# A fused token-mixing and transformer tower on one core: the values of the later sequences gathered from memory, and no operands for a sequence that does not exist

## The chip, the core and the metric

The kernel runs on one core of one Trainium2 chip. The metric is the device time of one launch in microseconds (us). TensorE is called PE in the profile, VectorE DVE, ScalarE ACT, GpSimd POOL; SyncE (SP) only starts transfers here. "Span" is the time from the first to the last profiled instruction.

## What is computed

Four sequences of 512 tokens (values 0 to 255) go through three layers; all is float32. Cut to what matters:

```
e        = one_hot(idx, 256)                       # 512 x 256 a sequence
K        = (toeplitz @ e) @ Wk.T ;  Q = e @ Wq.T
h        = tril(Q @ K.T) @ (e @ Wv.T) + 0.001      # token layer; e @ Wv.T are the "values"
h        = h + attention(layernorm(h))             # 16 heads of 16, softmax, output projection
h        = h + ffn(layernorm(h))                   # 256 -> 1024 -> gelu -> 256, with a small product
                                                   # of 16 early tokens added to either weight
```

Since e is a one-hot matrix, row t of `e @ Wv.T` is row `idx[t]` of `Wv.T`.

## The kernel before, in words

Float32 operands are split in a high and a low part (`..._h`, `..._l`), and a product is three matmuls: high by high, high by low, low by high. ACT copies a PSUM bank to the high part, DVE subtracts to get the low one. A one-hot operand is exact and needs no low part.

**Operands of the token layer** of one sequence, called here the sequence's operands: the one-hots (`one_hotT` on DVE from the tokens along the free side, L586; the other layout on GpSimd, L403, or DVE, L590); the queries `qg_product` (L971: four groups of two matmuls, each copied by ACT, L428); the mix `mix_product` (L977: two chunks, each of eight matmuls, ACT high part L437, DVE low part `mix_low` L628); and the values `ev_product` (L993: four blocks of four matmuls of 256 columns, copied by ACT at L433 to the tile `ev_pool`, 256 float32 of the high and 256 of the low table for each token). Before, all five sequences get them: sequence 0 and 1 in the prologue, and the loop turn of sequence b makes those of b + 2 at its end. There is a fifth row of tokens (`B + 1`), a copy of the first; the turn b = 2 makes operands that no sequence uses.

**One loop turn** (`sequence(b, more)`, one function of the same name in each engine's program; `more` is false for the last) is: 16 attention steps of four heads' blocks; the products of the next sequence's token layer lie between them from step 10 (`ATT_STEP`) on; then output projection, layernorm, the feed-forward layer, and the end of the turn. Each step has four score blocks transposed (`scoresT_block`, L1155), each with an exponential on ACT (L509), the product of probabilities and values of the step before (`weigh_values`, L1166), and, in steps 0 to 9, one or two score blocks whose row maximum DVE takes (`scores_for_max`, L1077, and `max_of`, L704). 64 such blocks belong to a sequence; 21 of them (`LEAD`) are done before its turn, 16 of those beside the feed-forward layer or, for sequence 0, in the prologue. The other 43 are spread over steps 0 to 9: five a step in steps 0 to 2, then four. PE may be at most three blocks ahead of the DVE.

**The end of turn b** on PE, in this order: the last feed-forward products, `qk_product(2)`, the turned maxima (L1084), the turned sums (L1412), `qk_product(3)` (L1058), the queries of chunk 0, `LOW_SUM` (L1431, which waits for DVE's `low2_low`, L906), the score block `FFN_MAX` (number 20), queries and mix of the rest, the values, and then step 0 of the next turn. On DVE: `one_hotT` twice, `max_low` (L709), `low2_low` (L906), `qk_low(2)` (L688), the maximum of block 20, `qk_low(3)`, the two output sums (L935), `mix_low` twice, and then the maxima of block 21 and on.

**Queues.** An engine works its program in order. SP starts nearly all transfers in one order: weights; the tokens of sequence 1 (L262); then for each sequence the stacks of queries and keys (`k_rows`, `q_rows`: six transfers of 128 KB for each of four head groups, L273 and L282) and the maxima (L290, 8 KB). The stacks of groups 0 to 2 are started ahead of a turn, then the output of sequence b (L322). PE waits for a group's stack at its first score block (number 16 g). GpSimd waits before a turn for the output transfers (`h_free`) and then adds the output bias (L385).

The fillers (`keep_busy`, L1090) are matmuls whose result nobody reads.

Of the kernel before, what the change touches and what calls it, by code (L numbers as in the profile page):

```python
# [49 lines left out]
def tower_kernel(nc, A):  # L50
    ctx = ExitStack()
    with ctx:
# [33 lines left out]
        idx_col = sb("idx_col", [P, (B + 1) * NT])  # L86
        idx_now = sb("idx_now", [P, NT])
# [79 lines left out]
        QG, EV, MIX = (0, 1, 0, 1), (0, 1, 6, 7), (2, 3)  # L167
        ATT_FIRST, TOK_FIRST, EV_FIRST, MIX_FIRST = (4, 5, 6, 7), (0, 1), (0, 1, 0, 1), (0, 1)
# [24 lines left out]
        idx_in = sem("idx_in")  # L193
        cols_in = sem("cols_in")
# [39 lines left out]
        def _(sp):  # L234
# [27 lines left out]
            sp.dma_start(idx_row, A["idx"][1].partition_broadcast(P)).then_inc(idx_in, 16)  # L262
            sp.wait_ge(stacks_set, 2)
# [40 lines left out]
            def sequence(b, more):  # L304
# [10 lines left out]
                if more:  # L315
                    wait("pv_done", STEPS)
                    sp.dma_start(idx_row, A["idx"][b + 2].partition_broadcast(P)).then_inc(idx_in, 16)
                    first_stacks(seq_waits(sp, b, 1))
# [11 lines left out]
        def _(pool):  # L330
# [46 lines left out]
            pool.wait_ge(ffn_l, 4)  # L377

            def sequence(b, more):

                wait = seq_waits(pool, b)
                pool.wait_ge(h_free, b * 64 + 1)
# [11 lines left out]
                for i in range(NT):  # L394
                    if more and i == NT - 1:
# [15 lines left out]
        def _(act):  # L411
# [11 lines left out]

            def tok_queries(wait):
                for j in range(ND):
                    for part in range(2):
                        wait("qg_sum", 2 * j + part + 1)
                        act.activation(qgT[part][:, j, :], bank[QG[2 * j + part]], ACT.Copy).then_inc(S["qg_made"], 1)  # L428

            def tok_values(wait, banks=EV):  # L430
# [36 lines left out]
            for j in range(ND):  # L467
                mix_high(first, j)
# [20 lines left out]
            tok_values(seq_waits(act, 0, 1), EV_FIRST)  # L489
# [7 lines left out]
            def sequence(b, more):  # L497
# [86 lines left out]
        def _(dve):  # L584
# [129 lines left out]
            for j in range(ND):  # L714
                mix_low(first, j)
# [42 lines left out]
            def sequence(b, more):  # L758
# [113 lines left out]
                if more:  # L872
# [49 lines left out]
                if more:  # L922
                    dve.wait_ge(idx_in, b * 16 + 48)
                    for j in range(ND):
                        one_hotT(j)
                    max_low(wait_next, 0)
# [568 lines left out]
```

## Time and profile before

| | us |
|---|---|
| median of 3 runs | 494.06 (493.67 to 494.55) |
| the profiled execution's own time | 494.4 |
| its span | 492.6 |
| PE busy | 471.5 |
| DVE busy | 335.5 |
| ACT busy | 275.5 |
| POOL busy | 62.6 |
| mean granted clock of PE | 0.991 |

In a timeline row the first number is the start in us from the span's start, the second the time from the first start to the last end of the merged instructions, then engine, line, operation, output and input tile, shapes (partitions x elements) and count; in brackets stands how long the engine was idle before it and who ended that. `128*128` is a weight block on PE. Names that share memory are shown by the pool: the queries show as `xT`, the mix as `tokT`, one-hots and masked products as `hot`, the token values as `ev_pool`.

### The profile page before, as it was taken

To read this page: it belongs to the slowest core of one execution; us is meant where nothing else is said; L and a number is where in the kernel's file an instruction comes from. 1 tells how busy PE (TensorE), PEld (TensorE's weight loads), DVE (VectorE), ACT (ScalarE), POOL (GpSimd) and SP (SyncE) were. 2 spreads that over 40 slices of the span, in tenths; PEclk is the share of its full clock that TensorE was granted. 3 is DMA by queue.
4 is the path that set the end of the run, shared out by engine and by line. 5 is a ranking of instruction groups with operands and counts; after the bars stand their busy time and mean duration, and the time that the engine had idled before them with its cause. 6 is when DMAs were issued, how large, how long until landed. Compare 5 with 4: busy or idle time off the path is not lost.

```text
span 492.6 us, 7241 instructions
## 1 busy us (share of the span) xinstructions
PE 471.5 (96%) x2665; PEld 330.3 (67%) x2665; DVE 335.5 (68%) x727; ACT 275.5 (56%) x502; POOL 62.6 (13%) x88
## 2 busy tenths in 40 slices
PE   4989899999999999999999999999999999998995
PEld 3877545575878855576878855566878855535685
DVE  3674977745877887745877887745877987715624
ACT  6566347675354377675353377675353377684441
POOL 3119000000300320001300320001300320001200
PEclk9999979999999999999999999999999999999999
DMA  7509024000450244000350244000350144000001
GB/s 213 204 13 116 24 43 67 1 3 23 72 57 0 38 74 67 1 3 23 69 61 1 36 74 65 3 1 23 68 62 1 33 77 65 3 1 2 0 1 43
DMA packets 14850, 21.32 MB, mean 43 GB/s; under 512 B 3168, under 2 KB 7136, under 8 KB 14816
## 3 DMA queue, kind: packets, MB, share of 16 engines
q1 hardware_dynamic: 14528, 20.61, 23.8%
q8 instruction: 21, 0.34, 0.3%
q10 hardware_dynamic: 288, 0.26, 0.2%
q14 instruction: 13, 0.11, 0.1%
HBM read 5.92 MB, written 2.10 MB: 16 GB/s over the span
## 4 chain that ended last, share of the span: by engine, by line
PE 87%; DVE 7%; ACT 3%; DMA 1%; issue 1%; SPq 0%; DVEq 0%; POOL 0%
PE bank L1155 13%; PE bank L1166 13%; PE bank L1077 11%; PE bank L1350 10%; PE bank L1339 10%; PE bank L953 8%; PE bank L1058 5%; DVE row_max L704 4%; PE bank L977 3%; PE bank L1254 2%; PE bank L971 2%; PE bank L993 2%; PE bank L1182 1%; PE bank L1041 1%; PE bank L1345 1%; PE bank L1321 1%
## 5 line engine op out<-in xcount | busy, mean ns | idle before, releaser
L704 DVE TENSOR_REDUCE row_max<-bank 128x1 f32<-128x512 f32 x256 | 163.3, 684 | 49.1 <-PE bank L1077 47.9
L509 ACT ACTIVATE probs<-bank 128x512 f32<-128x512 f32 x256 | 138.4, 603 | 71.5 <-PE bank L1155 70.9
L1077 PE MATMUL bank<-k_stack,q_stack 80*128 80x512 f32 x256 | 106.1, 421 | 1.9 <-DVE row_max L704 1.0
L1155 PE MATMUL bank<-q_stack,k_stack 98*128 98x512 f32 x256 | 100.7, 432 | 0.5 <-ACT probs L509 0.2
L1155 PEld LDWEIGHTS bank<-q_stack,k_stack 98*128 98x128 f32 x256 | 46.0, 191 | 58.9 <-ACT probs L509 35.4
L1166 PE MATMUL bank<-probs,v_ext 128*32 128x512 f32 x512 | 69.1, 612 | 0.7 <-ACT probs L509 0.7
L1077 PEld LDWEIGHTS bank<-k_stack,q_stack 80*128 80x128 f32 x256 | 48.8, 192 | 23.6 <-DVE row_max L704 15.3
L1350 PE MATMUL bank<-w_h,hot 128*128 128x272 f32 x256 | 57.1, 289 | 0.0
L1350 PEld LDWEIGHTS bank<-w_h,hot 128*128 128x128 f32 x256 | 43.6, 189 | 1.2 <-ACT hot L547 0.9
L365 POOL TENSOR_TENSOR rstd<-var_eps,minus_half 128x2 f32<-128x2 f32 x16 | 11.5, 721 | 252.9 <-DVE var_eps L655 252.9
L1350 PE MATMUL bank<-w_l,hot 128*128 128x272 f32 x128 | 36.9, 288 | 0.0
L553 ACT ACTIVATE probs<-bank,b_col 128x512 f32<-128x512 f32 x32 | 21.8, 681 | 25.9 <-PE bank L1345 25.9
L547 ACT ACTIVATE hot<-probs 128x512 fp32r<-128x512 f32 x32 | 20.3, 635 | 21.3 <-PE bank L1350 20.8
L881 DVE TENSOR_TENSOR hot<-probs,hot 128x512 fp32r<-128x512 f32 x32 | 21.9, 684 | 12.6 <-PE bank L1350 11.5
L452 ACT ACTIVATE qk_h<-bank,qk_bias 128x512 fp32r<-128x512 f32 x16 | 10.9, 688 | 27.4 <-PE bank L1058 27.4
L1350 PEld LDWEIGHTS bank<-w_l,hot 128*128 128x128 f32 x128 | 24.2, 189 | 2.1
L399 POOL TENSOR_TENSOR h<-h,b_row 128x256 f32<-128x256 f32 x16 | 11.9, 766 | 103.2 <-PE bank L1350 89.9
L1339 PE MATMUL bank<-xT_h,w_h 128*128 128x512 f32 x64 | 22.0, 419 | 2.6 <-ACT xT_h L446 1.4
L1166 PEld LDWEIGHTS bank<-probs,v_ext 128*32 128x32 f32 x512 | 10.1, 108 | 18.1 <-issue 11.6
L1339 PE MATMUL bank<-xT_h,w_l 128*128 128x512 f32 x64 | 22.1, 395 | 0.0
L682 DVE TENSOR_TENSOR xT_l<-bank,xT_h 128x512 fp32r<-128x512 f32 (+1 forms) x20 | 11.3, 580 | 15.8 <-ACT xT_h L446 15.7
L1339 PE MATMUL bank<-xT_l,w_h 128*128 128x512 f32 x64 | 19.4, 394 | 0.0
(178 smaller groups left out, 767.1 us busy)
## 6 DMA issues: line engine op xcount, KB each, us to landing
k_stack<-qk_h SPq DMA_DIRECT2D x32, 128.0 KB, 3.9
q_stack<-qk_h SPq DMA_DIRECT2D x32, 128.0 KB, 4.9
k_stack<-qk_l SPq DMA_DIRECT2D x16, 128.0 KB, 4.4
q_stack<-qk_l SPq DMA_DIRECT2D x16, 128.0 KB, 5.3
out_dram<-h SPq DMA_DIRECT2D x14, 128.0 KB, 4.0
probs<-in_idx_dram SPq DMA_DIRECT2D x5, 256.0 KB, 3.2
probs<-in_wqkvT_dram SPq DMA_DIRECT2D x1, 768.0 KB, 7.6
probs<-in_w2T_dram SPq DMA_DIRECT2D x1, 768.0 KB, 8.6
```

The costliest lines, as they stand in the source:

```text
L509: act.activation(probs_ring[:, s % PROBS, i, :], bank[scoresT_bank(n)], ACT.Exp, scale=float(HD) ** -0.5).then_inc(S["exped"], 1)
L547: act.activation(hidT[0][:, k % RING_H, :], gelu[:, k % GELUS, :], ACT.Copy).then_inc(S["hid_h"], 1)
L553: act.activation(gelu[:, k % GELUS, :], bank[UP[k % 3]], ACT.Gelu, bias=b1_col[:, k:k + 1])\
L704: dve.reduce_max(row_max[:, g % 2, at:at + 1], bank[max_bank(n, first)], axis=AX.X)\
L881: dve.tensor_tensor(hidT[1][:, k % RING_L, :], gelu[:, k % GELUS, :], f32(hidT[0][:, k % RING_H, :]), ALU.subtract).then_inc(S["hid_l"], 1)
L953: last = pe.matmul(out, lhs(a, k), rhs(c, k), start=(n == 0), stop=(n == len(passes) - 1))
L1058: last = pe.matmul(bank[QK[n]], wqkvT[a][:, k, P * f:P * (f + 1)], tokT[c][:, k, :], start=(k == 0 and a == 0 and c == 0), stop=(k == ND - ...
L1077: pe.matmul(bank[max_bank(n, first)], q_stack[0:80, g % SLOTS, at + P * i:at + P * (i + 1)], k_stack[0:80, g % SLOTS, at:at + T], start=Tr ...
L1155: pe.matmul(bank[scoresT_bank(n)], k_stack[0:STK, g % SLOTS, T * i + P * kb:T * i + P * (kb + 1)], q_stack[0:STK, g % SLOTS, T * i:T * (i ...
L1166: last = pe.matmul(bank[6][VW * i:VW * (i + 1), :], v_ext[:, kb, GH * g + i, :], probs_ring[:, s % PROBS, i, :], start=(kb == 0), stop=(kb ...
L1339: pe.matmul(bank[UP[k % 3]], w1[a][:, j, P * k:P * (k + 1)], xT[c][:, j, :], start=(n == 0), stop=False)
L1350: last = pe.matmul(bank[SUM[i]][:, 0:WX], hidT[a][:, k % (RING_H, RING_L)[a], P * i:P * (i + 1)], w2[c][:, k, :], start=(k == 0 and n == 0 ...
```

## The change

1. **Values by gather.** The split table of Wv.T (256 rows of 512 float32: high part, low part) is written once to memory (`value_rows`, two transfers of 256 KB on SP), and the tokens are loaded a second time in plain order, one element of 4 bytes at a time (2560 elements). GpSimd then gathers the values of sequence b + 1 into `ev_pool` at the start of turn b: four indirect transfers, each of 128 rows of 2 KB. PE waits for them in step 12. The products `ev_product`, their ACT copies and their banks go for all sequences but the first.
2. **No operands for sequence 4.** The turn b = 2 leaves out the tokens' transfer, one-hots, queries, mix and their copies. On PE six fillers stand in their place.
3. **Order at the end of a turn.** Chunk 0 of the mix now comes before the queries of chunk 1, in bank 2, the second chunk in bank 6; the waits of step 0 are spread accordingly. In the turn b = 2 the first output sum on DVE moves ahead of `qk_low(2)`.
4. **Prologue.** Without the values, two of the places between the first score blocks get one filler of 512 columns each.

```diff
@@ SP, prologue
             sp.dma_start(idx_row, A["idx"][1].partition_broadcast(P)).then_inc(idx_in, 16)
+            sp.wait_ge(idx_ready, 1)
+            sp.dma_start(idx_col_i[:, :], bass.AP(A["idx"].tensor, 0, [[1, P], [P, (B + 1) * NT]]),
+                         allow_slow_non_contiguous=True).then_inc(cols_in, 16)
+            sp.wait_ge(split_h, 2)
+            sp.wait_ge(split_l, ND + 2)
+            for part in range(2):
+                sp.dma_start(value_rows[:, D * part:D * (part + 1)].rearrange("(k p) n -> p k n", p=P),
+                             f32(wvT[part][:, :, :])).then_inc(rows_out, 16)
             sp.wait_ge(stacks_set, 2)
@@ GpSimd
+            def gather_values(b):
+                for i in range(NT):
+                    pool.indirect_dma_start(f32(ev_pool[:, 2 * D * i:2 * D * (i + 1)]), None, value_rows,
+                                            bass.IndirectOffsetOnAxis(ap=idx_col_i[:, b * NT + i:b * NT + i + 1], axis=0))\
+                        .then_inc(ev_in, 16)
             def sequence(b, more):
                 wait = seq_waits(pool, b)
+                if more:
+                    if b:
+                        seq_waits(pool, b, -1)("low_sum", 2)
+                    else:
+                        wait("tok_sum", 2)
+                    gather_values(b + 1)
                 pool.wait_ge(h_free, b * 64 + 1)
...
-                if more:
+                if b + 2 < B:
                     for i in range(NT):
                         pool.tensor_scalar(onehot[:, i, :], iota_free[:, :], idx_now[:, i:i + 1],
@@ ACT, end of a turn
-                    tok_queries(seq_waits(act, b, 2))
-                    for j in range(ND):
-                        mix_high(seq_waits(act, b, 2), j)
-                    tok_values(seq_waits(act, b, 2))
+                if b + 2 < B:
+                    wait_later = seq_waits(act, b, 2)
+                    tok_query(wait_later, 0)
+                    mix_high(wait_later, 0)
+                    tok_query(wait_later, 1)
+                    mix_high(wait_later, 1)
@@ DVE, end of a turn
-                if more:
+                if b + 2 < B:
                     dve.wait_ge(idx_in, b * 16 + 48)
                     for j in range(ND):
                         one_hotT(j)
+                if more:
                     max_low(wait_next, 0)
                     low2_low(0, slice(0, T))
+                if b + 2 == B:
+                    add_low(0)
+                if more:
                     qk_low(wait_next, 2)
                     max_of(wait_next, FFN_MAX)
                     qk_low(wait_next, 3)
+                for half in range(1 if b + 2 == B else 0, 2):
+                    add_low(half)
@@ PE, prologue
-            for i in range(ND):
-                ev_product(second, i, EV_FIRST)
...
-                if n in (2, 4):
-                    second("ev_made", n // 2)
-                    ev_product(second, n // 2 + 1, EV_FIRST)
-                elif n in (7, 8, 10, 11):
+                if n in (7, 8, 10, 11):
@@ PE, attention steps
                         if (s, i) == (ATT_STEP + 2, 3):
+                            pe.wait_ge(ev_in, 64 * (b + 1))
                             for n in (0, 1):
                                 tok_product(wait_next, n, TOK)
...
-                        if s == 0 and i < 2:
-                            wait_next("ev_made", i + 1)
+                        if more and s == 0 and i < 2:
+                            wait_next("qg_made", i + 3)
+                            if b:
+                                wait_last("out_made", i + 1)
                         if (s, i) == (0, 2):
                             wait("qk_l", 3)
+                            if more:
+                                wait_next("mix_l", 1)
+                        if more and (s, i) == (1, 0):
+                            wait_next("mix_l", ND)
...
                         scoresT_block(s, i)
-                        if (s, i) == (0, 0):
-                            wait_next("mix_l", ND)
+                        if not more and s == 0 and i < 2:
+                            wait_last("out_made", i + 1)
@@ PE, end of a turn
                     scores_for_max(b, 1, FFN_MAX)
-                    qg_product(wait_later, 1, 0)
+                if more and not later:
+                    keep_busy(6, 6)
+                if later:
                     wait_next("qk_l", 3)
                     mix_product(wait_later, 0)
-                    qg_product(wait_later, 1, 1)
-                    wait_next("qk_l", 4)
+                    for part in range(2):
+                        qg_product(wait_later, 1, part)
                     mix_product(wait_later, 1)
-                    for i in range(NT):
-                        if i == NT - 1:
-                            wait("out_made", 2)
-                        ev_product(wait_later, i)
```

(`later` is `b + 2 < B`; it also guards the queries of chunk 0.)

## Rows read from the trace of the kernel before

**Rows 1.** The page: busy time of PE and DVE, and PE's granted clock in 40 slices.
```profile
PE 471.5 (96%) x2665; PEld 330.3 (67%) x2665; DVE 335.5 (68%) x727; ACT 275.5 (56%) x502; POOL 62.6 (13%) x88
PEclk9999979999999999999999999999999999999999
```

**Rows 2.** Timeline, end of turn 0, all engines.
```profile
165.16 3.88 POOL L403 TENSOR_SCALAR hot<-iota_free,idx_now 128x256 fp32r<-128x256 f32 x4
...
168.87 0.39 PE L1077 MATMUL bank<-k_stack,q_stack 80*128 80x512 f32 x1
...
172.00 1.33 ACT L437 ACTIVATE tokT_h<-bank 128x512 fp32r<-128x512 f32 x2
172.02 0.58 SPq L282 DMA_DIRECT2D q_stack<-qk_l  x1
...
172.52 0.46 PE L993 MATMUL bank<-wvT_h,hot 128*128 128x256 f32 x2
172.62 1.43 DVE L628 TENSOR_TENSOR tokT_l<-bank,tokT_h 128x512 fp32r<-128x512 f32 x2 [0.78 <-ACT tokT_h L437]
...
174.47 0.40 PE L1155 MATMUL bank<-q_stack,k_stack 98*128 98x512 f32 x1
...
175.21 6.07 DVE L704 TENSOR_REDUCE row_max<-bank 128x1 f32<-128x512 f32 x10 [1.16 <-PE bank L1077]
...
178.10 2.81 POOL L385 TENSOR_TENSOR h<-tok,out_bias 128x256 f32<-128x256 f32 x4 [9.07 <-DMA out_dram<-h]
```

**Rows 3.** Timeline of PE and then DVE, turn 1, steps 1 to 4.
```profile
179.98 1.06 PE L1166 MATMUL bank<-probs,v_ext 128*32 128x512 f32 x8
180.97 0.50 PE L1155 MATMUL bank<-q_stack,k_stack 98*128 98x512 f32 x1
...
181.78 0.40 PE L1077 MATMUL bank<-k_stack,q_stack 80*128 80x512 f32 x1
...
185.28 2.48 DVE L704 TENSOR_REDUCE row_max<-bank 128x1 f32<-128x512 f32 x4 [0.27 <-PE bank L1077]
188.35 2.48 DVE L704 TENSOR_REDUCE row_max<-bank 128x1 f32<-128x512 f32 x4 [0.58 <-PE bank L1077]
```

**Rows 4.** Timeline, end of turn 2, whose operands nobody uses.
```profile
389.25 0.68 DVE L906 TENSOR_TENSOR ev_pool<-bank,ev_pool 32x512 fp32r<-32x512 f32 x1
...
389.49 0.63 PE L971 MATMUL bank<-hot,g_mat_h 128*128 128x512 f32 x2
...
389.88 0.59 SPq L290 DMA_DIRECT2D q_stack<-neg_max_l  x1
...
391.94 0.74 DVE L688 SCALAR_TENSOR_TENSOR qk_l<-bank,qk_bias,qk_h 128x512 fp32r<-128x512 f32 x1
...
392.60 1.28 DVE L935 TENSOR_TENSOR h<-bank,h 128x512 f32<-128x512 f32 x2
...
396.51 0.40 PE L1155 MATMUL bank<-q_stack,k_stack 98*128 98x512 f32 x1
...
397.25 6.07 DVE L704 TENSOR_REDUCE row_max<-bank 128x1 f32<-128x512 f32 x10 [1.16 <-PE bank L1077]
```

**Rows 5.** Timeline, prologue: values of sequence 1, first score blocks and maxima.
```profile
43.63 0.51 PE L993 MATMUL bank<-wvT_h,hot 128*128 128x256 f32 x2 [0.20 <-ACT xT_h L428]
...
44.70 0.39 PE L1077 MATMUL bank<-k_stack,q_stack 80*128 80x512 f32 x1
...
45.13 7.50 DVE L704 TENSOR_REDUCE row_max<-bank 128x1 f32<-128x512 f32 x12 [6.08 <-PE bank L1077]
...
52.80 2.48 DVE L704 TENSOR_REDUCE row_max<-bank 128x1 f32<-128x512 f32 x4 [0.18 <-PE bank L1077]
```

**Rows 6.** Transfers, us from issue to landing: issued at 38.5, then in 168 to 182.
```profile
q_stack<-qk_l SPq DMA_DIRECT2D x1, 128.0 KB, 5.7
...
q_stack<-qk_l SPq DMA_DIRECT2D x1, 128.0 KB, 4.9
```

**Rows 7.** The page: transfers of the whole run (packets, MB, share of 16 engines).
```profile
q1 hardware_dynamic: 14528, 20.61, 23.8%
```

**Rows 8.** The same for 183 to 186.5, and GB/s in 40 slices of 16 to 34.
```profile
q1 hardware_dynamic: 32, 0.01, 1.0%
...
GB/s 423 437 432 419 414 396 323 269 141 109 46 18 0 0 0 0 0 0 0 0 36 0 0 0 0 0 0 0 0 0 0 0 0 0 0 0 0 0 0 0
```

**Rows 9.** Windows of PE: stretch, busy, clock, DMA share, GB/s.
```profile
58.00:60.00 2.00, 1.45 (x6) 1.00 0.46 127
...
64.00:65.00 1.00, 1.00 (x3) 0.50 1.06 121
...
70.00:71.00 1.00, 1.00 (x5) 0.64 0.00 0
```

More of the change, by code:

```diff
@@ L394, in sequence @@
                 for i in range(NT):
-                    if more and i == NT - 1:
+                    if b + 2 < B and i == NT - 1:
                         wait("idx_taken", NT)
@@ L421, in _, with tok_query, tok_values @@
                 act.activation(g_mat[0][:, j, :], bank[j][:, 0:D], ACT.Copy).then_inc(g_split_h, 1)
+            def tok_query(wait, j):
+                for part in range(2):
+                    wait("qg_sum", 2 * j + part + 1)
+                    act.activation(qgT[part][:, j, :], bank[QG[2 * j + part]], ACT.Copy).then_inc(S["qg_made"], 1)
             def tok_queries(wait):
                 for j in range(ND):
[L426 to L430, printed above, removed]
+                    tok_query(wait, j)
+            def tok_values(wait, banks):
                 for i in range(NT):
@@ L467, in _ @@
             for j in range(ND):
-                mix_high(first, j)
+                mix_high(first, j, MIX_ZERO)
             tok_values(first, EV_ZERO)
@@ L714, in _ @@
             for j in range(ND):
-                mix_low(first, j)
+                mix_low(first, j, MIX_ZERO)
             weight_low(3)
@@ L921, in sequence, with add_low @@
                         low2_low(n, cols)
[L922 to L926, printed above, removed]
-                    low2_low(0, slice(0, T))
-                    qk_low(wait_next, 2)
-                    max_of(wait_next, FFN_MAX)
-                    qk_low(wait_next, 3)
-                for half in range(2):
+                def add_low(half):
                     wait("sum_added", 2 * half + 2)
@@ L936, in sequence @@
                         .then_inc(S["out_made"], 1)
+                if b + 2 < B:
+                    dve.wait_ge(idx_in, b * 16 + 48)
+                    for j in range(ND):
+                        one_hotT(j)
                 if more:
+                    max_low(wait_next, 0)
+                    low2_low(0, slice(0, T))
+                if b + 2 == B:
+                    add_low(0)
+                if more:
+                    qk_low(wait_next, 2)
+                    max_of(wait_next, FFN_MAX)
+                    qk_low(wait_next, 3)
+                for half in range(1 if b + 2 == B else 0, 2):
+                    add_low(half)
+                if b + 2 < B:
                     for j in range(ND):
@@ L986, in mix_product, with ev_product @@
                     mix_part(wait, j, part, banks)
-            def ev_product(wait, i, banks=EV):
+            def ev_product(wait, i, banks):
                 if i < ND:
@@ L1024, in _ @@
             for j in range(ND):
-                mix_product(first, j)
+                mix_product(first, j, MIX_ZERO)
             for i in range(NT):
@@ L1124, in _ @@
                         second("hot_made", NT)
-                        second("ev_made", ND + j + 1)
+                        second("qg_made", ND + j + 1)
                     mix_part(second, j, part, MIX_FIRST)
@@ L1142, in sequence @@
             def sequence(b, more):
-                wait, wait_next = seq_waits(pe, b), seq_waits(pe, b, 1)
+                wait, wait_next, wait_last = (seq_waits(pe, b, ahead) for ahead in (0, 1, -1))
                 def scoresT_block(s, i):
```

19 lines of the change are left out of this document (14 added, 5 removed).

## The prediction, made before the changed kernel ran

> **What bounds the kernel now.** I read the page first: PE is busy 96% of the span, DVE 68% [rows 1], so what leaves PE's path should show in the time, unless another engine holds the same place. Then the timeline of the end of a turn, because that is where the edits lie. PE is gapless from the last feed-forward products to step 0. The value products start at 172.52 and the first `scoresT` block of the next turn at 174.47, so they take 1.95 us of PE alone [rows 2]. From step 0 on another engine leads: DVE's maxima run without a gap from 175.21 (ten in 6.07 us, 0.607 each), and PE, at most three blocks ahead, waits for them [rows 2]. In steps 0 and 1 PE has 8 `scoresT` and 10 score blocks of 0.235 us (starts in the timeline follow at that distance, as 174.47, 174.70) and 1.0 us of `weigh_values` (179.98 to 180.97) [rows 2, 3], 5.2 us in all, but takes from 174.47 to 180.97, 6.5 us. So steps 0 and 1 are DVE's, with 1.3 us of slack on PE. Afterwards DVE shows idle time ahead of each run of four (0.27, 0.58 us) that ends with PE [rows 3]: PE leads. **The start of DVE's run of maxima, not that of PE's step 0, therefore sets when step 2 begins**, and each edit is priced by how much earlier that run starts.
>
> **Turns 0 and 1 (operands of sequences 2 and 3).** Removed: 16 matmuls, 1.95 us of PE, and four ACT copies behind them. The new order puts the mix of chunk 0 where the queries of chunk 1 were. It needs all one-hots, which GpSimd ends at 165.16 + 3.88 = 169.04; PE is through with block 20 at 168.87 + 0.24 = 169.11 [rows 2]. So at most 0.1 to 0.2 us of waiting. The same products follow (3.4 us) and step 0 could start at about 172.6. But DVE must do `mix_low` of chunk 1, the last product in both orders: ACT's copies ended at 173.33, DVE's two subtractions at 172.62 + 1.43 = 174.05 [rows 2]. In the new order they end at 174.05 to 174.25, and the first score block of the turn (about 172.9) has long been there. So the run of maxima starts at 174.15 instead of 175.21: **1.0 us a turn, 2.0 for both** (bounds: 0 if DVE's run is held by something late, 1.75 each if PE's gain came through whole). The wait of block 23 and on is by maxima, as before; the new waits of step 0 (queries copied by about 172.4, both output sums at about 171.9) end earlier than PE arrives.
>
> **Turn 2.** All operands go: on PE from 389.49 to 396.51, 7.0 us less `LOW_SUM` and block 20 (0.7 us) which stay [rows 4]. Again DVE decides. Its chain in the new order: `low2_low` ends at 389.93 (ACT's copy ahead of it is unchanged, so dropping the one-hots before it brings under 0.1) [rows 4]; `LOW_SUM` on PE about 0.5, to 390.4; then first output sum 0.64, `qk_low(2)` 0.74, the maximum of block 20 0.61, `qk_low(3)` 0.74, second output sum 0.64 (0.64 is half of 1.28) [rows 4]: 393.75. Then the run of maxima, which before began at 397.25 [rows 4]: **3.5 us earlier**. PE does `LOW_SUM`, block 20 and six fillers (1.4 us) and reaches step 0 at 392.0; the maxima of group 0, started at 389.88 + 0.59 by SP, are in place by then at the landing time of 1 to 2 us that so small a transfer leaves; step 0 has score block 22 behind the second output sum (393.75). From there PE has 4.5 us of work to step 2, DVE's run allows it at 403.0 - 3.5 = 399.5, so DVE holds it still. Bounds: 2.1 if the fillers and a late start of maxima both cost, 4.4 if DVE overlaps more.
>
> **Prologue.** Two of the four value blocks stand before the first score block, 43.63 to 44.70 [rows 5]. That block needs the stacks of group 0; the last of their transfers is issued at 38.5 and lands 5.7 us later, at 44.2 [rows 6]. So 0.35 us, not 1.07. The other two values (0.47 each) become fillers (0.235), another 0.5 of PE; but the 16 maxima end at 52.80 + 2.48 = 55.28 after starting at 45.13 [rows 5], 10.15 us against 16 x 0.62 = 9.9 at the least, so only 0.2 of it counts. **Together 0.5 us** (0 to 0.8).
>
> **What is added.** (a) The gathers. The trace has no indirect transfer and none from GpSimd. For issuing one: from SP's 0.58 us a transfer to twice GpSimd's 0.97 for a one-hot [rows 2], 2.3 to 7.8 us for four; I take 4. GpSimd waits 9.07 us for the output transfers at just that place [rows 2], so this is hidden, and the values are needed only in step 12, some 37 us on (12 steps of 3.07 us, the distance of DVE's runs at 185.28 and 188.35 [rows 3]). Cost 0. In the prologue the same holds: nothing that GpSimd does behind the gathers is asked for before step 12. (b) Their bytes: 4 x 128 packets of 2 KB, 32 for each of 16 DMA engines. At 420 GB/s, as in the weight loads [rows 8], 1 MB takes 2.5 us; at the 121 GB/s of the stacks [rows 9], 8.7. They run beside the stack transfers of group 2, whose last is issued at 172.02 and lands 4.9 us later [rows 2, 6], at 176.9; PE needs them for block 32, at 181.78 [rows 3], in the new kernel 180.8. So there are 3.9 us of cover: 0 at the fast rate; at the slow one, if all of it goes ahead, 4.8 us late. Loads from memory are nearest to the gathers, so I take 0.
>
> The Trainium skill, "DMA: Bandwidth & Descriptors", section "Queues, rings and completion order", says that each DMA engine takes turns between the queues at packet granularity. By that rule the stacks wait for at most as many packets as they have themselves, which leaves the 0 above and makes the full 4.8 us unlikely.
>
> (c) The second load of the tokens: 2560 elements of 4 bytes, 160 for each DMA engine. It is issued at about 14, served behind the weights at about 19 (the rate falls to nothing at 16 + 12 x 0.45 = 21) [rows 8], and the table's two stores, 1.2 to 4 us, and the first stacks (36) are behind it on the same queue. A packet of the whole run takes 0.238 x 492.6 x 16 / 14528 = 0.129 us [rows 7]; one of 512 bytes 0.010 x 3.5 x 16 / 32 = 0.018 us [rows 8]. So the load takes 2.8 to 20.6 us; small packets are the nearer row, and I take about 8. It ends at 29, with the stores at 32: hidden, by 4 us. (d) PE's six fillers are in the sum of turn 2.
>
> The skill, same page, section "Rules for kernel authors", states of a non-contiguous last dimension that it lowers to one descriptor per element. That speaks against this load and is the rule behind rival 3.
>
> **Sum.** 494.4 - 2.0 - 3.5 - 0.5 = 488.4 for the profiled execution (span 492.6 plus 1.8 around it). It lies 0.3 above the median of 494.06, so the median becomes **488.1 us**.
>
> **Rivals.**
> 1. *The gathers delay the stacks.* For: the DMA engines are fully busy then (share 1.06 in such a stretch [rows 9]). Against: 3.9 us of cover. With 1.3 us of stall in each of turns 1 and 2: 490.7.
> 2. *The clock.* PE's granted clock falls to its lower level, 1.2 GHz, once: 0.50 from 64 on, and 0.64 in 70 to 71, after the ends of the prologue in which PE was busy for 1.45 of 2 us [rows 9]. That stretch of nearly 7 us costs some 2.8 us. If the change shifts it away: 485.3. If the thinner start of turn 3 brings a second one: 490.9. There PE has work for about 80% of steps 0 and 1, as in the turns before, which kept the upper level; so the first is as likely as the second.
> 3. *Slower: the tokens' load holds up the first stacks.* The place is SP's queue before 36 us. It begins to cost when load and stores end after 35.8, at (35.8 - 21 - 2.5)/160 = 0.077 us a packet; it takes the whole gain of 6 us at 42.3, at 0.118 us; at the 0.129 us of the mean packet and 4 us of stores it ends at 45.6: 9.8 - 5.5 = 4.3 slower, 498.4. Against: the small-packet row is a seventh of that.
> 4. *The gain does not come through*: DVE's run is held by some other wait in turns 0 to 2, and only PE's removed work in turn 2 beyond it counts: 491.5.
>
> **Numbers.** Forecast 0.64; rival 1 0.11; clock better 0.07; second clock stretch 0.07; rival 3 0.06 (two thirds of it slower); rival 4 0.05. The range 485.4 to 490.9 holds the forecast's own spread (487.0 to 489.3), most of rivals 1 and 2, and leaves out rivals 3 and 4. What a measurement can tell from no change is 0.2%, 1.0 us: faster than 493.1 has 0.93, within 0.02, slower 0.05.
>
> **What would show it.** In the profile after: L993 with 8 + 8 matmuls; the gap from block 20 to step 0 about 3.6 us in turns 0 and 1 and under 2 in turn 2; the run of maxima starting about 5.3 us after block 20 (6.3 before) in turns 0 and 1 and under 4 in turn 2; DVE and not PE or a transfer as the last wait of steps 0 and 1; the first score block at 44.3 to 44.4. PE idle before block 32 with a transfer as releaser would show rival 1, a first score block after 45 rival 3, another 0.5 in the row of clocks rival 2. The prediction is wrong if the run of maxima starts on time and the turn still isn't shorter by as much.

## The result, and the profile after

The changed kernel takes **488.15 us**, median of 9 runs (485.76 to 491.39), against 494.06 (491.72 to 496.97, 9 runs) of the kernel before. The ratio is 0.9893, 95% interval 0.9865 to 0.9922. The profiled execution is 488.15 us with a span of 486.3; before, 494.4 and 492.6.

The page after: busy time by engine, PE's granted clock in 40 slices, the queues (packets, MB, share of 16 engines), and one group of DMA issues (count, KB each, median us to landing).

```profile
PE 461.3 (95%) x2585; PEld 319.6 (66%) x2585; DVE 331.9 (68%) x719; ACT 263.8 (54%) x480; POOL 70.7 (15%) x96
...
PEclk9989999999999999999999999999999999999999
...
q1 hardware_dynamic: 17504, 20.88, 23.6%
q0 software_dynamic: 960, 3.15, 2.8%
...
out_dram<-h SPq DMA_DIRECT2D x14, 128.0 KB, 6.3
```

PE has 80 matmuls less than in [rows 1] and 10.2 us less busy time, but the span is only 6.3 shorter: PE now waits more. A queue of its own (q0) appears for the gathers. The one 1.2 GHz stretch of this execution lies in the slice of 24 to 36 us; in [rows 1] it is in that of 62 to 74.

The end of turn 0 after, which answers to [rows 2]. Columns as there: start, duration, engine, line, operation, output and input; in brackets the idle time before and who ended it.

```profile
165.38 0.48 PE L1102 MATMUL bank<-tokT_h,wqkvT_h 128*128 128x512 f32 x1
...
168.28 0.39 PE L1121 MATMUL bank<-k_stack,q_stack 80*128 80x512 f32 x1
...
168.73 1.10 POOL L399 DMA_INDIRECT ev_pool<-value_rows,idx_col_i  x1 [0.28 <-PE bank L1479]
...
172.09 0.45 PE L1194 MATMUL bank<-q_stack,k_stack 98*128 98x512 f32 x1
...
172.64 0.95 POOL L399 DMA_INDIRECT ev_pool<-value_rows,idx_col_i  x1 [0.30 <-issue]
172.92 0.69 DVE L664 TENSOR_TENSOR tokT_l<-bank,tokT_h 128x512 fp32r<-128x512 f32 x1 [1.08 <-ACT tokT_h L472]
...
173.53 6.06 DVE L740 TENSOR_REDUCE row_max<-bank 128x1 f32<-128x512 f32 x10
...
174.27 1.09 PE L1121 MATMUL bank<-k_stack,q_stack 80*128 80x512 f32 x2 [0.32 <-DVE row_max L740]
...
179.28 0.50 PE L1194 MATMUL bank<-q_stack,k_stack 98*128 98x512 f32 x1
...
181.48 2.81 POOL L417 TENSOR_TENSOR h<-tok,out_bias 128x256 f32<-128x256 f32 x4 [7.90 <-DMA out_dram<-h]
```

Read it from block 20 (168.28). Step 0 begins 3.81 us later; before, it was 5.60 (168.87 to 174.47), so PE arrives 1.79 us earlier. The run of maxima begins 5.25 us behind block 20 and follows `mix_low` without a gap; before, 6.34. Step 2 (179.28) comes 11.00 behind block 20; before, 12.10 (180.97). PE's first waits in steps 0 and 1 are ended by DVE's maxima. The four gathers take GpSimd 0.95 to 1.10 us each, and it then waits for the output transfers as before [rows 2]; its additions start at 181.48, not 178.10. The value products are left in the prologue alone, 8 + 8 matmuls.

The end of turn 2 after, which answers to [rows 4]:

```profile
385.14 0.48 PE L1102 MATMUL bank<-tokT_h,wqkvT_h 128*128 128x512 f32 x1
...
387.69 0.39 PE L1121 MATMUL bank<-k_stack,q_stack 80*128 80x512 f32 x1
387.72 0.69 DVE L962 TENSOR_TENSOR h<-bank,h 128x512 f32<-128x512 f32 x1 [0.73 <-PE bank L1479]
387.91 1.54 PE L1134 MATMUL bank<-toep_h 128*128 128x512 f32 x6
388.33 0.74 DVE L724 SCALAR_TENSOR_TENSOR qk_l<-bank,qk_bias,qk_h 128x512 fp32r<-128x512 f32 x1
...
390.24 0.68 DVE L962 TENSOR_TENSOR h<-bank,h 128x512 f32<-128x512 f32 x1
390.84 6.15 DVE L740 TENSOR_REDUCE row_max<-bank 128x1 f32<-128x512 f32 x10
...
390.98 0.50 PE L1121 MATMUL bank<-k_stack,q_stack 80*128 80x512 f32 x1 [0.81 <-DVE h L962]
...
396.68 0.50 PE L1194 MATMUL bank<-q_stack,k_stack 98*128 98x512 f32 x1
```

DVE idles 0.73 us for `LOW_SUM` (387.72) and then works without a gap: output sum, `qk_low(2)`, block 20, `qk_low(3)`, output sum, and the run of maxima from 390.84. PE waits 0.81 us for the second output sum.

**One measure for all kernels.** From here on, a *stage* is the time from the first matmul of the turn's last query and key product (165.38 above) to the first `scoresT` block of step 2 (179.28). Its ends lie outside everything the change touches. For turns 0 and 2 both ends are in the two fences above; before, they are these (turn 0 ends at the 180.97 of [rows 3]):

```profile
165.98 0.48 PE L1058 MATMUL bank<-tokT_h,wqkvT_h 128*128 128x512 f32 x1
...
388.02 0.48 PE L1058 MATMUL bank<-tokT_h,wqkvT_h 128*128 128x512 f32 x1
...
403.00 0.50 PE L1155 MATMUL bank<-q_stack,k_stack 98*128 98x512 f32 x1
```

| us | turn 0 | turn 1 | turn 2 |
|---|---|---|---|
| before | 14.99 | 14.98 | 14.98 |
| after | 13.90 | 13.89 | 11.54 |
| gain | 1.09 | 1.09 | 3.44 |

That is 5.62 us. The span is 6.3 shorter. From step 2 of turn 0 to the next stage it is 96.03 us after and 96.75 before: that is the end of the old kernel's low clock, which ran to 70.7 [rows 9]. Up to step 2 of turn 0 nothing was gained in these two executions (69.35 and 69.23).

### The profile page after: what moved, and what is told of

Read it like the earlier page. It is cut to its first block, busy times and chain, and to the rows that moved or that the text cites. A ratio compares the mean times of both kernels' runs of the same rounds, so it can differ in the third digit from the quotient of the medians.

```text
span 486.3 us, 7067 instructions
## 1 busy us (share of the span) xinstructions
PE 461.3 (95%) x2585; PEld 319.6 (66%) x2585; DVE 331.9 (68%) x719; ACT 263.8 (54%) x480; POOL 70.7 (15%) x96
## 4 chain that ended last, share of the span: by engine, by line
PE 82%; DVE 9%; ACT 3%; DMA 2%; issue 1%; SPq 1%; DVEq 0%; POOL 0%; ACTq 0%
PE bank L1205 13%; PE bank L1194 13%; PE bank L1121 11%; PE bank L1397 10%; PE bank L1386 10%; PE bank L997 8%; DVE row_max L740 5%; PE bank L1102 4%; PE bank L1301 2%; PE bank L1021 2%; PE bank L1015 2%; PE bank L1221 1%; PE bank L1085 1%; DMA idx_col_i<-in_idx_cols_dram 1%; DMA q_stack<-qk_l 1%
## 5 line engine op out<-in xcount | busy, mean ns | idle before, releaser
L1194 PE MATMUL bank<-q_stack,k_stack 98*128 98x512 f32 x256 | 99.3, 426 | 0.5 <-ACT probs L543 0.2
L417 POOL TENSOR_TENSOR h<-tok,out_bias 128x256 f32<-128x256 f32 x16 | 11.2, 731 | 57.6 <-DMA out_dram<-h 57.6
```

What stands on the lines that cost most here:

```text
L1194: pe.matmul(bank[scoresT_bank(n)], k_stack[0:STK, g % SLOTS, T * i + P * kb:T * i + P * (kb + 1)], q_stack[0:STK, g % SLOTS, T * i:T * (i ...
```

## The experiments

Each profile gives the stages, which repeat to 0.03 us between kernels that share the code. The medians don't: they move by 2 us or more, which the later runs explain in part.

**The changed kernel again.**

> The changed kernel once more, as the control of this set. By my theory (the start of DVE's run of maxima sets when step 2 of a turn begins) the stage from score block 20 to the first score block of step 2 takes 11.0 us in turns 0 and 1 (12.1 in the kernel before), and that from the second product qk_product(3) of turn 2 to step 2 takes 11.5 (15.0 before), whatever the clock does in the prologue. Rival (accident): the 6 us between the two profiles are mostly where the low clock stretch fell; then these stages vary by 1 us or more between profiles, while the ratio stays near 0.989 only by luck. Expected ratio 0.988 to 0.990.

Stages 13.88, 13.90, 11.54; span 484.7; median 487.9 (486.58 to 490.45, 7 runs), ratio 0.9907 (0.9871 to 0.9944). Same stages, and a span 1.6 shorter than the first profile's: all of it lies ahead of step 2 of turn 0 (67.56 against 69.35). Behind the first stage it lost 0.2 us again (96.17 us to the next stage instead of 95.99); the gathers-only kernel shows at what.

**Only turn 2 without operands**, the trim-only kernel (the kernel before, values still by products):

```diff
-                if more:
+                if b + 2 < B:          # tokens, one-hots, queries, mix, values, their copies
...
+                if b + 2 == B:
+                    add_low(0)
...
+                if more and not later:
+                    keep_busy(6, 6)
```

> The kernel before with part 2 of the change alone: turn 2 makes no queries, mix or values, has the six fillers and the first output sum ahead; all values are still products, in the old order. My theory: turns 0 and 1 stay at 12.1 us from block 20 to step 2, turn 2 falls from 15.0 to 11.5 (DVE's chain: the output sums, two qk_low and a maximum are left), so 3.5 us off: about 490.6, ratio 0.993. Rival (PE's removed work counts in whole): 7.0 - 0.7 - 1.4 of fillers = 4.9 us off, 489.2. Rival (accident of the clock): no difference that repeats.

Stages 14.99, 15.00, 11.53. Turn 2's gain is this part alone, to 0.01 us. Median 488.59 (12 runs), ratio 0.992 (0.989 to 0.9951). Its stage alone gives 0.993, inside that interval.

**Only the gathers** (the changed kernel, turn 2 makes the operands of sequence 4 as turns 0 and 1 do):

```diff
-                if b + 2 < B:
+                if more:
...
-                later = b + 2 < B
+                later = more
```

> The changed kernel without its part 2: turn 2 makes tokens, one-hots, queries and mix of the sequence that does not exist, in the new order, and no values by product after sequence 0; so it is parts 1, 3 and 4 alone. My theory: all three turns gain 1.1 us (turn 2: 15.0 to 13.9), prologue 0.5: 3.8 us off, about 490.3, ratio 0.992. Rival (PE's removed work counts in whole): three times 1.95 and 1.5 in the prologue, 7.3 us off, 486.7. Rival (the gathers or the second load of the tokens cost what the products saved): 493 to 494.

Stages 13.90, 13.89, 13.89; median 490.3 (12 runs), ratio 0.993 (0.990 to 0.9961). So the gathers with the new order of queries and mix bring 1.09 us in each turn, and the two parts add up. No run separates the removed products from the new order.

Behind the first of these stages rival 1 of the prediction shows. Score block 32 in step 2 of turn 1 comes 1.47 us behind the step's first block (180.82 to 182.29) instead of 0.82 (179.28 to 180.10 in the changed kernel's profile), because the last stack it needs, issued at 173.59, landed at 182.15 only. (The row of block 32 names a maximum of DVE that ended at the same moment; in no other profile does block 32 wait for one.) In the changed kernel that stack, issued at 172.51, landed at 179.68: 0.4 us ahead of block 32. In the kernel before it was 4.9 (176.91 to 181.78). The changed kernel's DMA view of 168 to 185 has for it 7.2 us to landing against the 4.9 of [rows 6], and the kernel with another order in turn 2 alone, further below, has the wait by name:

```profile
q_stack<-qk_l SPq DMA_DIRECT2D x1, 128.0 KB, 7.2
```

```profile
180.60 0.47 PE L1121 MATMUL bank<-k_stack,q_stack 80*128 80x512 f32 x1 [0.21 <-DMA q_stack<-qk_l]
```

With the gathers at this place, block 32 of turn 1 is late in five of the nine profiles in which the landing was recorded, by 0.05 to 0.65 us; in turn 2 the stack is always over 1.6 us early.

**Tokens from an array already in the tile's order**, so that the second load has no 4-byte elements:

```diff
-            sp.dma_start(idx_col_i[:, :], bass.AP(A["idx"].tensor, 0, [[1, P], [P, (B + 1) * NT]]),
-                         allow_slow_non_contiguous=True).then_inc(cols_in, 16)
+            sp.dma_start(idx_col_i[:, :], A["idx_plain"]).then_inc(cols_in, 16)
```

> The changed kernel, but the tokens in plain order come from an array that the host lays out in rows of 80 bytes, 128 packets instead of 2560 elements of 4 bytes. My theory (the load is hidden): the table's stores start and end some 7 us earlier, the first score block and the time stay: 488.1, and the first stacks are issued at the same distance from PE's first queries. Rival 3 of the prediction (the load holds up what is behind it on SP's queue): the first score block comes 1 us or more earlier relative to PE's first queries, and the time falls by as much. A second question is whether the changed kernel's later first tokens (8.6 us against 7.3) come from this load: it is behind them, so they should not move for that reason.

Stages 13.88, 13.88, 11.54; median 489.5 (484.93 to 491.66, 9 runs), ratio 0.9922 (0.9888 to 0.9956): not better. SP's queue shows what the elements do. First the changed kernel, then this one:

```profile
13.10 0.74 SPq L270 DMA_DIRECT2D idx_col_i<-in_idx_dram x1
13.95 7.42 SPq L275 DMA_DIRECT2D value_rows<-wvT_h  x1
21.41 0.47 SPq L275 DMA_DIRECT2D value_rows<-wvT_l  x1
37.12 1.33 SPq L287 DMA_DIRECT2D k_stack<-qk_h  x2
```

```profile
12.90 0.59 SPq L274 DMA_DIRECT2D value_rows<-wvT_h  x1
13.53 0.58 SPq L274 DMA_DIRECT2D value_rows<-wvT_l  x1
```

With the elements, the issue of the next transfer takes 7.42 us instead of 0.59. That is the blocking that rival 3 of the prediction needed. The page counts 2431 packets under 512 B less without them. But the last store is issued at 21.41 and lands 2.5 us later, at 23.9, and the first stack is issued at 37.12: 13 us of cover.

**The last `mix_low` behind the first maxima, and another order in turn 2.** After showed DVE idle for 1.08 us ahead of `mix_low` of chunk 1 while score blocks seemed to wait.

```diff
                 for n in range(LEAD, NG * MG):
                     max_of(wait, n)
+                    if b and more and n == LEAD + 1:
+                        mix_low(wait_next, 1)
...
-                if b + 2 == B:
-                    add_low(0)
                 if more:
                     qk_low(wait_next, 2)
+                if b + 2 == B:
+                    add_low(0)
...
-                    for j in range(ND):
-                        mix_low(seq_waits(dve, b, 2), j)
+                    mix_low(seq_waits(dve, b, 2), 0)
```

> The changed kernel with DVE's order altered in two places only: in turns 0 and 1 the low part of the mix's second chunk comes behind the maxima of blocks 21 and 22 instead of ahead of them, and in turn 2 qk_low(2) comes ahead of the first output sum. PE has the same work in the same order. My theory: DVE's idle time ahead of its run of maxima (1.08 us for the mix's high part, 0.73 us for LOW_SUM) is what sets step 2, so turns 0 and 1 fall from 11.0 to 10.3 or 10.4 us, turn 2 from 11.5 to 10.9, 2 us off the changed kernel: about 486.1, ratio 0.984. Rival (PE sets it): PE's work is unchanged, so nothing: 488.1. Rival: PE now waits for that low part at step 1 and loses it again: 0 to +0.5.

Stages 13.86, 13.84, 10.87; median 488.21 (12 runs), ratio 0.9906 (0.9876 to 0.9937). Turn 2 gave the 0.67 us expected, the others 0.05 and not 0.65: that half of the theory fell. The next kernel has the later `mix_low` alone.

> The changed kernel with only the first of the two DVE reorderings: the low part of the mix's second chunk behind the maxima of blocks 21 and 22, in turns 0 and 1. My theory: 0.6 to 0.7 us off in each of the two turns (11.0 to 10.3 or 10.4), turn 2 unchanged at 11.5, in all 1.3 off the changed kernel. Rival (PE sets step 2): nothing in any turn.

Stages 13.85, 13.85, 11.53; median 486.99 (4 runs), ratio 0.9874 (0.9835 to 0.9914). DVE at the end of turn 0 says why the edit brings nothing:

```profile
171.91 1.29 DVE L740 TENSOR_REDUCE row_max<-bank 128x1 f32<-128x512 f32 x2 [1.04 <-PE bank L1122]
173.12 0.68 DVE L664 TENSOR_TENSOR tokT_l<-bank,tokT_h 128x512 fp32r<-128x512 f32 x1
173.71 4.86 DVE L740 TENSOR_REDUCE row_max<-bank 128x1 f32<-128x512 f32 x8
```

The idle time is still 1.04 us; it only stands ahead of the maxima now, and PE ends it. Block 21, the first that DVE can reduce, is computed in PE's step 0, behind the last mix product. `mix_low` or the maximum: either way DVE starts when PE is through with the mix, and has 11 operations to do from there.

**The gathers behind the bias additions**, some 12 us later in the turn:

```diff
-                if more:
-                    (wait for the values' last use)
-                    gather_values(b + 1)
                 pool.wait_ge(h_free, b * 64 + 1)
...
                         .then_inc(S["bias_added"], 1)
+                if more:
+                    (the same wait)
+                    gather_values(b + 1)
```

> The changed kernel with the four gathers of each turn behind GpSimd's additions of the output bias, so they run when the stacks of group 2 and the output transfers have landed. My theory (the gathers cost nothing where they are): output transfers land about 2 us earlier (4.0 us after issue as in the kernel before, not 6.3), but stages and time stay: 11.0, 11.5, 488.1. Rival 1 of the prediction (the gathers' packets delay the stacks): steps 2 and 3 of turns 1 and 2 shorten, up to 1.3 us each.

Stages 13.88, 13.89, 11.51, but median 491.34 (489.17 to 493.07, 10 runs), ratio 0.9959 (0.9925 to 0.9993): 3.2 us worse than the changed kernel. I had expected this place to be free. The output transfers do land earlier, in 3.6 us. But from step 2 of turn 1 to the next stage it takes 97.17 us instead of 95.99, and 96.90 instead of 95.98 a turn later, 2.1 of the 3.2 us; the intervals of the two medians cover the rest. The chain of events in turn 1 (timeline of this kernel, all engines):

```profile
181.13 1.10 POOL L399 DMA_INDIRECT ev_pool<-value_rows,idx_col_i  x1 [0.16 <-issue]
...
183.75 0.59 SPq L304 DMA_DIRECT2D q_stack<-neg_max_l  x1
...
185.03 0.94 POOL L399 DMA_INDIRECT ev_pool<-value_rows,idx_col_i  x1 [0.30 <-issue]
...
186.59 0.50 PE L1191 MATMUL bank<-q_stack,k_stack 98*128 98x512 f32 x1 [0.88 <-DMA q_stack<-neg_max_l]
...
297.81 0.50 PE L1191 MATMUL bank<-q_stack,k_stack 98*128 98x512 f32 x1 [1.03 <-DMA q_stack<-neg_max_l]
```

The maxima of group 1 (8 KB each) are issued between the gathers, and PE needs them within 3 us. The DMA view of 181 to 192 us, first of this kernel, then of the changed one (KB each, median us to landing):

```profile
ev_pool<-value_rows,idx_col_i POOLq DMA_INDIRECT x4, 4.8
q_stack<-neg_max_h SPq DMA_DIRECT2D x1, 8.0 KB, 2.9
q_stack<-neg_max_l SPq DMA_DIRECT2D x1, 8.0 KB, 2.8
```

```profile
q_stack<-neg_max_h SPq DMA_DIRECT2D x1, 8.0 KB, 1.8
q_stack<-neg_max_l SPq DMA_DIRECT2D x1, 8.0 KB, 1.8
```

They land 1.0 us later, and that is PE's wait of 0.88 and 1.03. This is rival 1's mechanism, with other transfers than I named. The changed kernel escapes this wait, since DVE's run of maxima, and not a transfer, holds PE while its gathers are issued; there they slow the stacks, as shown above. The Trainium skill, "DMA: Bandwidth & Descriptors", section "Queues, rings and completion order", has each engine take turns between queues packet by packet. The trace agrees: the 8 KB issued at 183.75, behind two gathers, landed 2.8 us later, while a gather took 3.4 to 6.8; they were slowed, not put behind all of it.

**Turn 2 without its six fillers:**

```diff
-                if more and not later:
-                    keep_busy(6, 6)
```

> The changed kernel without the six fillers at the end of turn 2. My theory: PE reaches step 0 up to 1.4 us earlier but the run of maxima still starts when DVE has done its second output sum, so the stage stays at 11.5 us and the time at 488.1; the first exponentials come earlier. Rival (the fillers keep the clock up): PE's granted clock shows 0.5 in a stretch of turn 3 that the changed kernel has at 1.0, and the time rises by 2 to 3 us. Rival (the fillers delay step 0 on the path): the stage shortens by up to 1.4.

Stages 13.88, 13.88 and **14.40**; median 491.53 (487.39 to 493.89, 10 runs), ratio 0.995 (0.9916 to 0.9985). PE in windows (length, busy, instructions, granted clock, DMA share, GB/s):

```profile
386.00:388.00 2.00, 1.41 (x8) 1.00 0.03 8
388.00:390.00 2.00, 0.97 (x3) 1.00 0.54 136
390.00:392.00 2.00, 1.34 (x3) 0.55 1.10 144
```

and in the changed kernel:

```profile
386.00:388.00 2.00, 1.65 (x10) 1.00 0.02 4
388.00:390.00 2.00, 2.00 (x10) 1.00 0.50 131
390.00:392.00 2.00, 1.19 (x5) 1.00 0.98 133
```

From 386 to 390 PE is busy for 2.38 of 4 us, with the fillers for 3.65. Without them the granted clock is at its lower level, 1.2 GHz, from about 390.2 on. 2.86 us of turn 2's 3.44 are lost. The second half of rival 2, a new low stretch at the start of turn 3, is real, and six matmuls of 0.235 us stand between it and the kernel.

**Turn 2's order alone** (the second edit of the pair above, on the changed kernel).

> The changed kernel, with one edit in turn 2 alone: qk_low(2) before the first output sum on DVE, so that score block 22 of PE's step 0 and SP's stack transfer start 0.65 us earlier. Theory (DVE's order decides turn 2, as e5 showed it by 10.87 us for the stage against 11.54): from the start of qk_product(3) to step 2 of turn 3 10.87 us, turns 0 and 1 unchanged at 13.90, median 0.7 us below the changed kernel's, ratio to the kernel before 0.988. Rival (in e5 it took the later mix_low of turn 1 as well): 11.5 us, no difference.

Stages 13.90, 13.91, **10.87**; median 488.14 (485.35 to 489.82, 6 runs), ratio 0.9887 (0.9844 to 0.9931). The stage is 0.67 us shorter, as expected; the median doesn't show it, and the spread of 4.5 us is the reason to look at the prologue.

**Fillers in the prologue.** In the profiles so far, low-clock stretches of the prologue fall at 11 to 16, 31 to 38 or 59 to 71 us, in some executions and not in others (none at all in the kernel with plain tokens). The kernel below has the order of turn 2 just shown and four fillers where PE waits for the normalised tokens:

```diff
             turn_tok(first)
+            keep_busy(7, 4)
```

> As e8, and four fillers of 512 columns on PE (0.94 us at 2.4 GHz) where the prologue waits for the normalised tokens' copies; in the changed kernel PE was busy there for 1.03 of 2.00 us (32 to 34) and the granted clock fell to 0.50 from 34 to 37.3. Theory (the clock falls behind the idle time): the clock stays at 1.00 from 30 to 40, the first score block comes 1.7 us earlier relative to the first tokens' landing (its distance to the int-to-float copy of the tokens' numbers falls from 37.9 to about 36.2), ratio 0.985. Rival (a low stretch comes in any case and only moves): one of at least 3 us begins elsewhere before 72, ratio 0.988. Second rival: the fillers delay the first product by up to 0.3 us, nothing else changes.

Median 486.51 (484.63 to 489.69, 6 runs), ratio 0.986 (0.9818 to 0.9902). The clock held from 30 to 40, but it did so in the kernel just above too, without these fillers. Low stretches came at 11 to 18 and 65 to 72. What the four alone do stays open.

The next one adds fillers among the last maxima of the prologue. The text below says eight and that of the last run four; the edit has five.

```diff
-            keep_busy(7, 2)
+            keep_busy(7, 3)
             first("max_l", 1)
             for n in range(MG + 1, LEAD):
                 scores_for_max(0, 0, n)
-                keep_busy(7, 1)
+                keep_busy(7, 2)
```

> As e9, and eight more fillers, one in each place between the maxima of the last score blocks of the prologue, where PE was busy for 1.44 to 1.53 of 2 us (56 to 62) and the granted clock fell to 0.50 from 60 on in the kernel before, e2, e5 and e7. Theory: no low stretch between 56 and 72 in the profile, the time from the first score block to step 2 of turn 0 is 22.9 us (24.5 to 25.2 where the stretch came), and the runs spread less (highest less lowest under 3 us, 5.6 for the changed kernel), median 1 us or more below e9. Rival (DVE leads there, and the fillers only delay the blocks): 23 to 24 us and no gain in the median.

Median **485.01 (483.84 to 485.98, 6 runs)**, ratio 0.9828 (0.9792 to 0.9863), and a spread of 2.1 us against 5.6. From the first score block to step 2 of turn 0 it takes 23.00 us (22.9 in the others without a low stretch at 59 to 72, 24.5 to 25.2 in those with one). PE in windows, first the kernel with four fillers, then this one:

```profile
60.00:64.00 4.00, 3.12 (x11) 1.00 0.28 68
64.00:68.00 4.00, 3.90 (x11) 0.74 0.79 131
68.00:72.00 4.00, 4.00 (x13) 0.50 0.00 0
```

```profile
60.00:64.00 4.00, 3.74 (x12) 1.00 0.68 120
64.00:68.00 4.00, 3.90 (x20) 1.00 0.10 11
68.00:72.00 4.00, 4.00 (x24) 1.00 0.01 2
```

The last run puts the same nine fillers into the kernel before, with nothing of the change.

> The kernel before with the fillers of e10 (four behind the transposes of the tokens, four between the last maxima of the prologue) and nothing of the change. Theory (the change is worth 5.6 us in the turns and about 0.5 in the prologue, and the fillers keep the clock up whatever the kernel): median 485.0 + 5.6 + 0.65 (the order of e8) + 0.5 = 491.7, ratio to the kernel before 0.996, highest less lowest under 3 us, and no low stretch between 56 and 72 us. Rival (part of the change's gain in the medians is the clock's, as its prologue happens to fall better): the fillers give the kernel before more than e10 got, median 490 or less. Second rival (the fillers only work on the changed prologue): no change, 493.5 and a spread of 5 us.

Stages 14.99, 15.00, 14.99; median 491.03 (489.81 to 493.07, 12 runs), ratio 0.9945 (0.9917 to 0.9973); mean clock of its 12 runs 0.993 to 0.999. The theory gave 491.7. So the fillers are worth 2.7 us to the kernel before by the ratio, 3.4 by the two medians, and they serve both kernels. That is the fairest pair: 491.03 without and 485.01 with the change, 6.0 us, of which 0.65 is DVE's other order in turn 2. The two were measured in different sessions on different chips; by the ratios, 0.9945 and 0.9828, it is 5.8 us, give or take 2. **The change itself is worth 5.1 to 5.4 us when the clock is steady**, against 5.62 from the stages.

The new prologue itself seems to cost clock. A low stretch at 11 to 18 or 31 to 37 us shows in nine of the eleven profiles of kernels with it, and in none of the three with the old one. The mean granted clock over all runs is 0.990 in the kernel before (30 runs) and 0.992 in the trim-only kernel (12), which keeps the old prologue, but 0.987 and 0.985 in the changed kernel (9 and 7) and 0.986 in the gathers-only kernel (12). No run shows which of the prologue's edits does it, or what it costs.

## Why the prediction was right, and where not

- **Turns 0 and 1, 1.0 us each: right.** 1.09 each. The run of maxima starts 5.25 us behind block 20 (5.3 forecast); PE came 1.79 us earlier and 0.70 of that bought nothing, because DVE still had `mix_low` ahead of the run. The gathers-only kernel has it in all three turns.
- **Turn 2, 3.5 us: right.** 3.44, and the trim-only kernel has all of it. DVE's chain took 5.70 us from the stage's start to the run of maxima (385.14 to 390.84), 5.73 forecast (388.02 to 393.75), with two small misses that cancel: the wait for `LOW_SUM` ended 2.58 us behind the start, not 2.38, and the five operations took 3.12 us, not 3.37, as each starts before the row of the one ahead ends.
- **Prologue, 0.5 us: the mis-sized term.** Ahead of the first score block it is there: from the issue of the first stack to that block 9.33 us, before 9.77, and over all profiles 9.33 to 9.64 with the new prologue, 9.76 to 9.77 with the old (0.35 forecast). Behind it nothing came: from the first block to step 2 of turn 0 23.00 us, against 23.02, in the pair with a steady clock (0.2 forecast). In that pair step 2 of turn 0 comes 59.44 us behind the copy that DVE makes of the first tokens as they land, against 59.55: 0.1 us arrives. That is one pair, and the stretch from the tokens to the first stack took 27.6 us in the kernel before and 26.5 in the trim-only kernel, whose code is the same there, so 0.1 and 0.4 can't be told apart.
- **The first score block** was forecast at 44.3 to 44.4 and came at 46.45, later than the 45 that I had named as the sign of rival 3. It wasn't rival 3: the first stack was issued at 37.12, long after the stores had landed. The first tokens landed 1.3 us later (8.58, before 7.32) and a low-clock stretch (33.7 to 37.1) lay ahead of it. The repeat of the changed kernel had 7.56 and its first block at 44.69. Whether either belongs to the change stays open: the tokens landed at 6.9 to 7.3 us in the three profiles with the old prologue and at 6.8 to 9.1 in the eleven with the new, and low stretches this early came with the new one alone.
- **The sum, 6.0: right within 0.6, partly by cancelling.** Turns 5.62 instead of 5.5, prologue 0.1 to 0.4 instead of 0.5. That the median came within 0.05 us of the forecast is luck: the repeat had 487.9, and the ratios of the two, 0.9893 and 0.9907, give 5.3 and 4.6 us. The profiled pair gave 6.25: 5.62 from the stages and 0.7 from the end of the old kernel's low stretch behind step 2 of turn 0, less 0.1 ahead of that step. Each of the two executions had one low stretch in its prologue, of 3.4 us after and 6.8 before (mean clock 0.994 and 0.991).
- **The gathers, 0: right in the profiled execution, with far less cover than I took.** Issuing four takes 4.9 us (168.73 to 173.59), I took 4. In turns 1 and 2 landing takes 5.3 to 7.7 us, and no wait of PE names them. The 12 gathers made 960 packets, 80 each; I took 128. What I hadn't forecast: the output transfers issued beside them land in 6.3 us, not 4.0, and GpSimd's additions start 3.4 us later. They had cover.
- **The tokens' load, hidden: right; its size was too high.** I took 8 us of load and an end at 32; it was over by 23.9. Rival 3 fell by 13 us of cover, not by the 4 I gave it.
- **Rival 1** (the gathers delay the stacks) is real. I gave the last stack of group 2 3.9 us of cover and took its landing as unchanged; it landed in 7.2 us instead of 4.9, was issued 0.5 later and was needed 1.7 earlier, which left 0.4. In the profiled execution that was enough; elsewhere it cost up to 0.65 us in turn 1, not the 1.3 in each of two turns that I priced. With the gathers 12 us later other transfers are hit: about 1 us in each of two turns.
- **Rival 2**: its better half, a prologue without the low stretch, came in neither profile of the changed kernel. Its worse half would have happened without the fillers. I wrote that "PE has work for about 80% of steps 0 and 1"; that holds for steps 0 and 1, but what decided was the gap in front of them. **Rival 4** fell: the run of maxima started when DVE's chain allowed it, and nothing else held it.

## What to carry to other kernels

Price a cut on the busiest engine by what the next engine in the chain still has to do: here 1.95 us of PE work came out as 1.09, and 7 us as 3.44, each readable beforehand from the start of DVE's run. When bulk transfers are added, look for the small transfer on the path (8 KB of maxima) that is issued among them, and put the bulk where an engine, not a transfer, ends the wait. Count the cover of the other transfers as it will be afterwards: here the bulk made the stack land later and the gain itself made it needed earlier, and 4.9 us of cover became 0.4. And when runs of one kernel spread by 5 us, look for PE's granted clock where it half idles, before trusting a median to 1 us: nine short fillers made both kernels some 3 us faster and their runs comparable.

## What the runs showed of the hardware

- A transfer of 2560 elements of 4 bytes held the issue of the next one on the same queue for 7.42 us (0.59 with plain rows).
- A gather of 128 rows of 2 KB takes GpSimd 0.95 us (the first 1.10), 1.25 apart, and lands 5.3 to 7.7 us after its issue beside the stack transfers of the changed kernel's turns 1 and 2, 3.4 to 6.8 behind the bias additions.
- Beside such gathers an 8 KB transfer lands in 2.8 to 2.9 us instead of 1.8, a 128 KB store in 6.3 instead of 4.0, and the last 128 KB stack transfer in 7.2 instead of 4.9 (8.6 in the gathers-only kernel).
- PE's clock fell to 1.2 GHz behind 4 us in which PE was busy for 2.38, and not behind 3.65 with six fillers in the gap; in the prologue it fell at different places in different executions of the same code. Why it sometimes falls at 11 to 16 us, and why the first tokens landed 1.3 us later in one of two profiles, weren't explained.
